# Attention tiles of four heads by four batches, two tiles' scores from the two row halves of the array, and norm gains folded into the weights

### What does this kernel compute?

```python
def attention(q, k, v, src_mask, dam, zero_pad, gammas):
    scores = einsum('bhqd,bhkd->bhqk', q, k) / sqrt(dk)
    sc = where(dam, scores, NEG)
    sc = softmax(sc) * src_mask * dam
    distcum, disttot = cumsum(sc), sum(sc)
    pos = abs(arange(S)[None] - arange(S)[:, None])
    dist = sqrt(clip((disttot - distcum) * pos, 0.0, None))
    te = clip(exp(dist * -softplus(gammas)), 1e-05, 100000.0)
    scores = scores * te
    scores = where(src_mask, scores, NEG)
    scores = where(dam, scores, NEG)
    scores = softmax(scores)
    ...
    return einsum('bhqk,bhkd->bhqd', scores, v)

def transformer_layer(bmask, query, key, values, apply_pos, p):
    dam = gen_dam(p['alphas'], p['E'], bmask) == 0
    k, q, v = heads(key @ kW.T + kb), heads(query @ kW.T + kb), heads(values @ vW.T + vb)
    concat = merge(attention(q, k, v, src_mask, dam, bmask == 0, gammas))
    x = layernorm(query + concat @ oW.T + ob) * ln1_g + ln1_b
    if apply_pos:
        x = layernorm(x + relu(x @ w1.T + b1) @ w2.T + b2) * ln2_g + ln2_b
    return x
```

### What was edited?

- A tile is now four heads by four batches: two batches in the partitions (column halves) and two side by side in the free dimension (`j`). Tiles t and t+1 of a pair are the lower and upper four heads of the same four batches.
- Scores of both tiles of a pair are issued together: heads 0 to 3 lie in rows 0 to 63 of the array and write one bank, heads 4 to 7 in rows 64 to 127 and write the other. `kx` has half the columns. The scores of a pair are issued after both earlier raw copies.
- The mask matmuls have 64 rows instead of 128. The causal mask is issued ahead of the next scores, and the raw copy is done in the tile's own step, after its exponential, not in the next.
- Weighted values: batches alternate in the inner loop, and `vx` is laid out by the new tiles.
- Norm gains and biases, except those of the output norm, are folded in the setup into the weights and biases that follow. Of the five norms of a round four now end in one pass; the output norm keeps two.

```diff
-        kx = [sb(f"kx{n}", [P, H, TOK]) for n in range(L)]
+        kx = [sb(f"kx{n}", [P, HP, TOK]) for n in range(L)]
...
+            def column(k, first_one, more=()):
+                nc.tensor.matmul(psT[:, k], *first_one, start=True, stop=not more, skip_group_check=True)
+                for n, (weights, at, vector) in enumerate(more):
+                    nc.tensor.matmul(psT[:, at], weights, vector, start=False, stop=n == len(more) - 1, skip_group_check=True)
+
+            column(slice(OB * L, OB * L + L), (centre[:], cols[:, OB, :]), [(centre[:], slice(OB * L + 2, OB * L + 3), cols[:, B1, 1:2])])
+            column(slice(BF2 * L, BF2 * L + L), (centre[:], cols[:, BF2, :]),
+                   [(centre[:], slice(BF2 * L + l, BF2 * L + l + 1), cols[:, B1, l:l + 1]) for l in (0, 2)])
+            column(slice(0, L), (identf[:], cols[:, HKB, :]), [(kWT[:, 2], slice(2, 3), cols[:, B1, 1:2])])
+            column(slice(L, 2 * L), (identf[:], cols[:, VB, :]), [(vWT[:, 2], slice(L + 2, L + 3), cols[:, B2, 0:1])])
+            for n, l in enumerate((0, 2)):
+                at = 8 * L + n * FC
+                column(slice(at, at + FC), (identf[:], b1c[:, l, :]),
+                       [(w1T[:, n, k * P:(k + 1) * P], slice(at + k, at + k + 1), cols[:, B1, l:l + 1]) for k in range(FC)])
+            nc.tensor.matmul(psT[:, TOK - 1:TOK], identf[:], cols[:, HKB, 0:1], start=True, stop=True).then_inc(wT_ready, 1)
+            pe.wait_ge(wT_done, WT_DONE)
...
+            def over_batches(ap):
+                return ap.unsqueeze(1).to_broadcast([S, BT, HP * S])
+
+            def halves(x):
+                return slice(x * S, (x + 1) * S), slice(x * HP * S, (x + 1) * HP * S)
 
             def scores(i, layer, c, t):
 
-                n = tile_no(i, layer, c, t)
-                after(pe, raw_done, n + 1 - 2)
+                if t % 2:
+                    return
+                n = tile_no(i, layer, c, t)
+                after(pe, raw_done, n)
                 if t == 0:
                     pe.wait_ge(done["key"], job_count(i, "key", layer, c))
                     pe.wait_ge(kx_filled[layer], line(i, 16 * H, 16 * H * (c + 1)))
                     if first(i, c):
                         pe.wait_ge(mask_ready, BT * (layer + 1))
-                nc.tensor.matmul(psS[t % 2][:], identb[:], mask_bias[:, layer], start=True, stop=False, skip_group_check=True)
-                for b in range(BT):
-                    tok = slice((t * BT + b) * S, (t * BT + b + 1) * S)
-                    last = nc.tensor.matmul(psS[t % 2][b * S:(b + 1) * S, :], kh[:, layer, tok], kx[layer][:, :, tok],
-                                            start=False, stop=True, skip_group_check=True)
-                last.then_inc(scores_ready, 1)
+                for x in range(2):
+                    half, own = halves(x)
+                    nc.tensor.matmul(psS[x][:], twins[half], over_batches(mask_bias[half, layer, own]),
+                                     start=True, stop=False, skip_group_check=True)
+                for j in range(BT):
+                    for b in range(BT):
+                        first_token = (t * BT + j * BT + b) * S
+                        tok = slice(first_token, first_token + S)
+                        for x in range(2):
+                            half, _ = halves(x)
+                            last = nc.tensor.matmul(psS[x][b * S:(b + 1) * S, j * HP * S:(j + 1) * HP * S], kh[half, layer, tok],
+                                                    kx[layer][half, :, tok], start=False, stop=True, skip_group_check=True)
+                            if (j, b) == (BT - 1, BT - 1):
+                                last.then_inc(scores_ready, 1)
 
             def causal(i, layer, c, t):
 
                 n = tile_no(i, layer, c, t)
+                x = t % 2
+                half, own = halves(x)
                 pe.wait_ge(shift1_done, n + 1)
-                nc.tensor.matmul(psS[t % 2][:], identb[:], causal_bias[:, BMASK[layer]], start=False, stop=True,
+                nc.tensor.matmul(psS[x][:], twins[half], causal_bias[half, BMASK[layer]], start=False, stop=True,
                                  skip_group_check=True).then_inc(causal_ready, 1)
 
...
-                for b in range(BT):
-                    for g in range(HP):
+                for g in range(HP):
+                    for b in range(BT):
                         last = nc.tensor.matmul(psO[b * S:(b + 1) * S, g * VW:(g + 1) * VW],
-                                                PT[t % 2][:, g, b * S:(b + 1) * S], vx[layer][:, t * BT + b, g, :],
+                                                PT[t % 2][:, g, b * S:(b + 1) * S], vx[layer][:, (t // 2) * HP + (g // 2) * BT + b, (t % 2) * 2 + g % 2, :],
                                                 start=True, stop=True)
...
-                    nc.tensor.matmul(dst[:], centre[:], x1T[:] if layer == 2 else xT[:, layer], start=True, stop=False)
+                    nc.tensor.matmul(dst[:], centre_g[:, 1] if layer == 2 else centre[:], x1T[:] if layer == 2 else xT[:, layer],
+                                     start=True, stop=False)
...
-                    pe.wait_ge(affine_done, norm_no(i, layer, c, 1) + 1)
+                    pe.wait_ge(scaled, norm_no(i, layer, c, 1) + 1)
...
-                        nc.tensor.matmul(dst[:], centre[:], xfT[:], start=True, stop=False)
+                        nc.tensor.matmul(dst[:], centre_g[:, layer], xfT[:], start=True, stop=False)
...
                 stage(i, r, 3, logitsT)
                 jobs(i, PARTS * r + 1)
+                stage(i, r, 0, causal)
                 stage(i, r, -1, scores)
-                stage(i, r, 0, causal)
                 jobs(i, PARTS * r + 2)
...
-            nc.scalar.mul(cols[:, HKB, :], cols[:, HKB, :], 0.5).then_inc(wT_done, 1)
             targets = [(oWT[:].rearrange("p l d -> p (l d)"), psJ[2][:, 0:L * D]),
                        (w2T[:, 0].rearrange("p c d -> p (c d)"), psJ[0][:]), (w2T[:, 1].rearrange("p c d -> p (c d)"), psJ[1][:])]
             for n, (dst, src) in enumerate(targets):
                 act.wait_ge(wT_ready, n + 1)
                 nc.scalar.copy(dst, src).then_inc(wT_done, 1)
             act.wait_ge(wT_ready, 4)
-            for n in (OB, BF2):
-                nc.scalar.copy(cols[:, n, :], psT[:, n * L:(n + 1) * L]).then_inc(wT_done, 1)
+            nc.scalar.mul(cols[:, HKB, :], psT[:, 0:L], 0.5).then_inc(wT_done, 1)
...
+            for dst, src in ((cols[:, VB, :], psT[:, L:2 * L]), (cols[:, OB, :], psT[:, OB * L:OB * L + L]),
+                             (cols[:, BF2, :], psT[:, BF2 * L:BF2 * L + L]), (b1c[:, 0, :], psT[:, 8 * L:8 * L + FC]),
+                             (b1c[:, 2, :], psT[:, 8 * L + FC:8 * L + 2 * FC])):
+                nc.scalar.copy(dst, src).then_inc(wT_done, 1)
+            for dst, src, n, l in ((kWT[:, 2], kWT[:, 2], G1, 1), (vWT[:, 2], vWT[:, 2], G2, 0), (w1T[:, 0], w1T[:, 0], G1, 0),
+                                   (w1T[:, 1], w1T[:, 1], G1, 2), (centre_g[:, 0], centre[:], G1, 0),
+                                   (centre_g[:, 1], centre[:], G1, 1), (centre_g[:, 2], centre[:], G1, 2)):
+                nc.scalar.activation(dst, src, ACT.Copy, scale=cols[:, n, l:l + 1]).then_inc(wT_done, 1)
             act.wait_ge(wT_done, WT_DONE)
...
-                                vx[layer][e * S:(e + 1) * S].rearrange("p (t b) g c -> p t b g c", b=BT)[:, :, b, :, e * DK:(e + 1) * DK],
+                                vx[layer][e * S:(e + 1) * S].rearrange("p (t b) g c -> p t b g c", b=BT)[:, :, b, :, e * (DK + 1):e * (DK + 1) + DK],
...
                 stage(i, r, 2, roots)
-                stage(i, r, 1, keep_raw)
                 jobs(i, PARTS * r)
                 stage(i, r, 2, decays)
                 norms(i, PARTS * r)
@@ -663,6 +700,7 @@
                 norms(i, PARTS * r + 1)
                 stage(i, r, 3, probs)
                 stage(i, r, 0, exp1)
+                stage(i, r, 0, keep_raw)
                 jobs(i, PARTS * r + 2)
                 stage(i, r, 1, logs)
                 norms(i, PARTS * r + 2)
...
-                nc.vector.tensor_tensor(att[:, layer, t].rearrange("p (g e d) -> p g e d", g=HP, e=2),
-                                        att_parts[:, :, 0:2 * DK].rearrange("p g (e d) -> p g e d", e=2),
-                                        rden2[:, t].unsqueeze(3).to_broadcast([P, HP, 2, DK]), ALU.mult).then_inc(att_done, 1)
+                first_pair, own = t // 2 * 2, slice(t % 2 * D // 2, (t % 2 + 1) * D // 2)
+                nc.vector.tensor_tensor(att[:, layer, first_pair:first_pair + BT, own].rearrange("p j (h d) -> p j h d", h=HP),
+                                        per_j(att_parts[:, :, 0:DK]), per_j(rden2[:, t].unsqueeze(2).to_broadcast([P, H, DK])),
+                                        ALU.mult).then_inc(att_done, 1)
...
             def scale(i, place, layer, c, which):
 
@@ -782,20 +824,6 @@
```

(74 more changed lines are left out.)

3 lines of the change are left out of this document (removed).

### What does the profiler show before the change?

The page is one execution under the profiler, slowest core; times in us unless marked ns, Lnnn a source line. Parts: engine busy times, 40 slices in busy tenths (PEclk is TensorE's granted clock), DMA queues, the critical chain, the costliest instruction groups (busy, mean ns, idle before and its releaser), DMA issues.

```text
span 1278.5 us, 23638 instructions
## 1 busy us (share of the span) xinstructions
PE 1141.2 (89%) x6618; PEld 556.4 (44%) x6618; DVE 1140.3 (89%) x2105; ACT 1002.8 (78%) x1835; POOL 902.8 (71%) x993
## 2 busy tenths in 40 slices
PE   3777899999999999999999999999999999999866
PEld 2343444444444444444444444444444444444423
DVE  5867999999999999999999999999999999989661
ACT  1657888788888888888888889788887888888652
POOL 4847877777677777767776876867787776777360
PEclk9779999999999999999999999999999999999977
DMA  5000000000100000100010010001000001000000
GB/s 127 9 17 18 26 18 26 22 11 25 25 25 16 27 22 8 29 21 25 16 32 17 9 32 16 25 21 29 16 25 19 14 25 25 26 18 17 5 13 9
DMA packets 25112, 28.89 MB, mean 23 GB/s; under 512 B 10564, under 2 KB 12532, under 8 KB 25076
## 3 DMA queue, kind: packets, MB, share of 16 engines
q1 hardware_dynamic: 20424, 26.89, 7.8%
q10 hardware_dynamic: 4652, 1.57, 0.7%
HBM read 10.87 MB, written 4.98 MB: 12 GB/s over the span
## 4 chain that ended last, share of the span: by engine, by line
PE 38%; DVE 23%; issue 14%; ACT 10%; POOL 8%; DMA 4%; SPq 1%; DVEq 0%; POOLq 0%; ACTq 0%
PE psJ L483 8%; POOL tree L907 7%; PE psJ L492 7%; PE psS L414 5%; PE psO L440 4%; DVE W L736 4%; DVE neg L757 4%; DVE W L753 3%; DMA xT<-in_x 3%; PE psT L381 3%; DVE normed L786 2%; PE psJ L490 2%; DVE E L728 2%; ACT vx L607 2%; DVE neg L721 2%
## 5 line engine op out<-in xcount | busy, mean ns | idle before, releaser
L915 POOL TENSOR_TENSOR W<-W,decay 128x512 f32<-128x512 f32 x192 | 244.2, 1272 | 100.8 <-DVE W L736 100.8
L907 POOL TENSOR_TENSOR tree<-tree 128x128 f32<-128x128 f32 (+1 forms) x384 | 285.9, 744 | 30.1
L736 DVE TENSOR_TENSOR_SCAN W<-E,keep 128x512 f32<-128x512 f32 x192 | 283.3, 1475 | 5.2 <-ACT E L558 5.2
L907 POOL TENSOR_TENSOR tree<-E 128x256 f32<-128x256 f32 x192 | 168.6, 878 | 153.4 <-ACT E L558 152.9
L922 POOL TENSOR_TENSOR W<-W,rden 128x512 f32<-128x512 f32 x192 | 200.4, 1044 | 43.3 <-DVE rden L746 39.0
L414 PE MATMUL psS<-kx,kh 128*64 128x512 f32 x768 | 211.2, 629 | 0.0
L440 PEld LDWEIGHTS psO<-vx,PT 128*64 128x64 f32 x3072 | 157.9, 140 | 112.6 <-issue 104.9
L440 PE MATMUL psO<-vx,PT 128*64 128x34 f32 x3072 | 179.6, 229 | 4.8 <-ACT PT L587 2.4
L558 ACT ACTIVATE E<-E 128x512 f32<-128x512 f32 x192 | 120.6, 628 | 63.9 <-DVE E L728 63.5
L569 ACT ACTIVATE W<-W,small 128x512 f32<-128x512 f32 x192 | 138.3, 720 | 37.7 <-POOL W L922 36.1
L483 PE MATMUL psJ<-xfT,w1T 128*128 128x512 f32 x256 | 133.6, 616 | 28.8 <-DVE xfT L815 28.8
(11 more groups left out here) (86 smaller groups left out, 1628.5 us busy)
## 6 DMA issues: line engine op xcount, KB each, us to landing
kx<-kh SPq DMA_DIRECT2D x384, 32.0 KB, 1.9
xT<-in_ctx SPq DMA_DIRECT2D x16, 256.0 KB, 2.6
xT<-in_x SPq DMA_DIRECT2D x16, 256.0 KB, 2.6
out<-outT SPq DMA_DIRECT2D x16, 256.0 KB, 2.0
skew<-hidden ACTq DMA_DIRECT2D x1, 768.0 KB
hT<-skew ACTq DMA_DIRECT2D x2, 384.0 KB, 5.4
kx<-in_L_xattn_w SPq DMA_DIRECT2D x1, 512.0 KB, 3.8
w1T<-in_L_xattn_w SPq DMA_DIRECT2D x1, 512.0 KB, 5.5
```

The lines of the kernel that those rows point to most:

```text
L736: nc.vector.tensor_tensor_scan(W[t][:, ::-1], E[t][:, 1:H * S + 1][:, ::-1], keep[:, BMASK[layer]][:, ::-1], 0.0, ALU.add, ALU.mult).then_ ...
L907: nc.gpsimd.tensor_tensor(tree[k][:], src[:, :, 0:half], src[:, :, half:2 * half], ALU.add).then_inc(tree_step, 1)
L915: nc.gpsimd.tensor_tensor(W[t][:], W[t][:], decay[:, layer], ALU.mult).then_inc(decay_done, 1)
```

### How fast was the old version?

| | |
|---|---|
| median of three runs | 1289.16 us |
| the profiled execution's own time | 1280.63 us |
| its span | 1278.5 us |
| granted TensorE clock, mean | 0.976 |
| TensorE matmul busy | 1141.2 us (89%) |
| TensorE weight load busy | 556.4 us (44%) |
| VectorE busy | 1140.3 us (89%) |
| ScalarE busy | 1002.8 us (78%) |
| GpSimd busy | 902.8 us (71%) |

### What was predicted before the run?

VectorE was taken to bound the kernel (busy 569.05 of 600 us), TensorE almost level (563.30). Sum: 1289 - 47 VectorE + 8 setup - 5 less waiting for TensorE + 3 new order = 1248 us, range 1218 to 1282.

### Faster or slower?

Slower: a run takes 2.4% more time than it did.

The changed kernel takes 1322.97 us (median of four runs, 1315.56 to 1325.34) against 1291.06 us of the kernel before beside it (1288.38 to 1293.93): a ratio of 1.0237, with a 95% interval of 1.0187 to 1.0287. The change makes the kernel slower by 2.4%.

What follows compares the result with a forecast made beforehand.

Steps and rivals of the forecast that it cites:

- VectorE's saving of 47 us: On VectorE, 64 of the 80 gain-and-bias passes (xfT, yT, x1T) go, 46.6 us, entered in the sum as 47.
- TensorE's saving: On TensorE, scores and mask of two tiles cost what one tile's did if row halves run together: about 143 us less.
- its two named terms: TensorE's score matmuls and mask matmuls, 211.2 and 74.0 us before, each to be halved.
- The step that failed: Shift-to-scores path of 2.7 to 3.8 us, mostly hidden behind VectorE's 4.3 us of other work; a few us lost.
- The counter-case: ScalarE stands for TensorE's causal mask, TensorE for ScalarE: 0.8 us in 96 pairs, about 1325 us; chance of slower 0.12.
- The longer setup: Before the first projection, about twenty tiny matmuls and thirteen small ScalarE operations in series: some 8 us added.

Runs made afterwards that it cites:

- the fastest variant: Changed kernel with the pair's mask and scores moved to the end of TensorE's step: 1257.21 us, ratio 0.9784 to the kernel before.

### Why was the prediction wrong?

The prediction was 1248 us, within 1218 to 1282; the kernel takes 1322.97 us, 2.4% more than before. The direction was wrong, with a chance of 0.82 given to faster and 0.12 to slower.

**The main cause.** Ahead of each pair's mask and scores TensorE waits until ScalarE has made the second raw copy of the pair before; the wait stands in the middle of TensorE's step, and everything behind it in TensorE's fixed order (scores, projections and feed-forward jobs, weighted values, the next transposes) waits with it. In the profile of the changed kernel this is 87.5 us in 93 waits over the span, and 0.91 us a pair in the steady stretch, 240 to 1200 us (70.0 us, 77 waits). With the pair's mask and scores put at the end of TensorE's step, and nothing else changed, that wait fell from 70.0 to 2.9 us in the steady stretch, and the kernel took 1257.21 us, 66 us less (58 by the ratios to the kernel before) and 2.2% under the kernel before. With the same late place but an empty wait for the raw copy left where the scores had been, it took 1339.38 us: that one wait costs 82 us (77 by the ratios). So the late place without the standing brings the gain, and the late place with it brings none: the standing is what turns the expected gain into a loss. Its exact price in the changed kernel is not measured by this, since with the late place it acts by making the scores late (VectorE waits 85.6 us for them, against 3.8 us in the changed kernel).

**VectorE's saving of 47 us, right as work, wrong as time.** The passes that apply gain and bias to three of the four activation tiles cost 46.6 us before and are gone. Other VectorE work grew (the second shift from 139.9 to 149.1 us), and its whole busy time fell by 33.6 us (1140.3 to 1106.7). But it is time only if VectorE sets the pace. With the scores issued one tile at a time in the old orders, and all the rest of the change kept, the 13 rounds between the first and the 14th output took 961.1 us against 957.1 before, with TensorE busy 94% of the steady stretch in both. The forecast had said that both engines must be relieved together, and this fits it.

**TensorE's saving, right in its two named terms.** The forecast was that mask and scores of two tiles would cost what those of one did, 143 us less in all. They fell from 74.0 + 211.2 to 39.0 + 111.6 us, by 134.6 us. In the trace the two mask matmuls take 0.39 us together and the score matmuls of both tiles 1.09 us together, which is what one tile took before. The Trainium skill (page "TensorEngine Tiling (Array Packing)", section "Tiling Modes", Key Properties) says that different tiles of the array load weights and multiply in parallel; the trace agrees, with 111.6 us against 222.3 us when the halves worked one after the other. Not forecast: the weighted values, with batches alternating between the column halves, fell from 179.6 to 131.9 us. TensorE's busy time nevertheless fell by only 91 us (1141.2 to 1050.3). The other groups of matmuls grew by 48 us together, at a mean granted clock of 0.95 instead of 0.976, and the groups overlap less than before.

**The step that failed.** The prediction compared the path from the second tile's shift through exponential, raw copy and scores (2.7 to 3.8 us) with VectorE's other work (4.3 us), found it mostly hidden, "with a few us lost", and put 3 us into its sum for the new order. For VectorE's direct wait the comparison is right: in the steady stretch of the changed kernel it waits only 3.8 us for scores. What was left out is that TensorE does not work during the end of that path: it stands in order, with other engines' inputs queued behind. That standing, and not 3 us, is the price of the new order: 66 us came back when it was taken away by moving the scores. The loss comes back by detours, seen in the same stretch as VectorE's waits for the decay factor from ScalarE, for the weighted values and for the tree sums:

```profile
DVE W L791 <- ACT psE L619: 33.7, 26, 2.5
DVE rden L808 <- PE psO L471: 16.5, 16, 3.3
DVE den L780 <- POOL tree L954: 10.8, 12, 0.9
DVE x1T L843 <- PE psJ L509: 9.6, 13, 1.4
DVE neg L759 <- PE psS L442: 3.8, 13, 0.6
```

In the kernel before, the same stretch has 19.1 us for the decay factor and 5.9 us for the weighted values. With the scores last it has 7.9 and 2.1 us, but 15.4 us for the scores and 17.7 us for the output projection of layer 1 (the line of x1T above): VectorE waits more for these two and much less for the others.

**The counter-case was the right mechanism.** The strongest way to the other side named ScalarE standing for the causal mask and TensorE for ScalarE, with a loss of 0.8 us in each of 96 pairs, and 1325 us. TensorE's standing was 0.91 us a pair, the 66 us that came back are 0.69 us a pair, and the kernel took 1322.97 us. That the total is so close is partly luck: the loss does not follow the standing one for one. With a raw copy shortened so that the steady standing fell from 70.0 to 41.7 us, the 13 rounds got only 9.6 us shorter, and 7.3 us shorter when the same length was taken off another ScalarE instruction (which left 60.6 us of standing). ScalarE's part in the mutual standing is smaller than TensorE's: with the first tile's raw copy put back into its old place, ScalarE's waits for the causal mask fell from 89.8 to 4.9 us, and the kernel took 1305.24 us, 18 less (11 by the ratios).

**The setup, and the start.** The longer setup was put at 8 us. The first score matmul starts at 37.4 instead of 28.7 us, 8.7 later; in eight variants that were run with the same setup, or nearly, it starts at 34.7 to 38.3 us, 6.0 to 9.6 later, so this part differs by a few us from one execution to the next. The first output is 19.0 us later, so another 10.3 us are lost while the pipeline fills. In that stretch the granted clock of TensorE is mostly lower: 0.76 from 60 to 120 us and 0.86 from 120 to 240 us, against 0.89 and 0.99 before, which means more of the time at 1.2 instead of 2.4 GHz. In the 30 us ahead of it TensorE had been busy 12.6 us (at a granted clock of 0.96), against 22.7 us (at 0.77) before. That this is what lowered the clock is not shown: with the scores issued one tile at a time in the old orders TensorE was busy 22.2 us of those 30 (at 0.56), and the clock behind them was 0.70 and 0.85. How the 10.3 us divide between clock and standing was not tried. With the scores last the first output comes only 6.0 us later than before. But the three executions in which the first scores came at 37.4 to 38.3 us, the changed kernel's among them, also have the latest first outputs (238.6 to 240.8 us, against 225.6 to 235.8 in the other six), so a part of the 19.0 us may belong to the execution and not to the kernel. The difference in the rounds is counted from the first output on and has no part in this.

**The whole sum.** 19.0 us at the start, 26.1 us in 13 rounds (of 75.6 instead of 73.6 us), and 0.9 us less at the end make the 44.2 us between the two profiled spans. With the scores last the rounds are 71.7 us, the first output is 6.0 us later, and the kernel lies 30 us under the kernel before, where 41 us had been forecast for the change itself.

**Left open.** Why a partly shortened standing gives back so little, by which of the detours above each microsecond travels, and why the clock is lower while the pipeline fills, the runs do not settle.

### What carries over to other kernels?

When two consumers' buffers are refilled in one go, the refill waits for the later of two releases; look at where that wait stands in the fixed order of the engine that does the refill, not only at whether the consumer will be served in time. Put the refill behind the work of that step that does not need it, if the consumer can wait for it: here this one line was worth 66 us, and turned a loss of 2.4% into a gain of 2.2%, but with the scores issued one tile at a time the same late place cost 84 us. Where two engines are both over 93% busy, take work off both before expecting time. Count an in-order wait as lost room on the engine that stands, and measure its price: here it was 82 us for 72.9 us of standing in one place, and about 10 us for 28 us of it in another.

### What did the runs show of the hardware?

- Float32 matmuls of 64 rows by 64 columns ran in both row halves of the array at once: the eight score matmuls of a pair (16 records, median 0.38 us each) took 1.09 us, and with one row half at a time the same work took twice as long (222.3 against 111.6 us in all). Two bf16 matmuls of 64 rows by 512 columns took 0.39 us together, as one alone did. That the two column halves worked at once as well fits the overlap of the records, but no run isolates it.
- The 16 weighted-value records of a tile took 0.66 instead of 0.91 us with the two column halves taken in turn, instead of four matmuls in one half and then four in the other. The layout of their moving operand changed too, so the order is the likely cause and not an isolated one.
- The mean granted clock was 0.976 before and 0.95 after, and 0.936 in the fastest variant (each over one profiled execution), which was faster all the same.
